# Cross attention with a gated feed-forward: key tiles in steps of three, three banks for scores

### Which function is being tuned?

```python
# x (4, 512, 512), ctx (4, 1601, 512), 16 heads of 32
def mha(q, k, v):                       # q = layernorm(x), k = v = ctx
    scores = einsum('bhqd,bhkd->bhqk', qh, kh) / sqrt(32)
    causal = ki <= qi + (1601 - 512)
    attn = softmax(where(causal, scores, -10000.0), axis=-1)
    return einsum('bhqk,bhkd->bhqd', attn, vh)
x = x + tanh(g_xattn) * mha(layernorm(x), ctx, ctx)
h = silu(layernorm(x) @ w_gate) * (layernorm(x) @ w_up)      # inner width 2048
x = x + tanh(g_ffn) * keep_2_largest_of_each_4(h) @ w_down
```

### What does the change do?

Periods have five steps of three, three, three, two and two tiles instead of seven. `ps_m` becomes the third score bank; the maxima's rows and the turned outputs go into the output bank that is idle at that time (turned outputs into its second half). In the last pair, which has no chunks to compute, scores go round six banks instead of four. Up to two of a step's chunks come before the values and the others after them, where before it was all but one before. Two chunks of the third pair move forward into the first part.

```diff
+S_BANKS = 3
-    JOIN_STEP = 5
-    TURN_O_STEP, ADD_STEP, STATS_STEP, ROW_STEP = 3, 3, 4, JOIN_STEP
-    CHUNKS_AT = [3, 2, 2, 2, 2, 0, 3]
+    PAIR_STEPS = [[0, 1, 2], [3, 4, 5], [6, 7, 8], [9, 10], [11, 12]]
+    JOIN_STEP = 3
+    TURN_O_STEP, ADD_STEP, STATS_STEP, ROW_STEP = 1, 1, 2, JOIN_STEP
+    CHUNKS_AT = [4, 3, 3, 0, 4]
+    CHUNKS_SECOND = [4, 4, 4]
+    SECOND_EARLY = 2
...
-        ps_s = [es.enter_context(nc.psum_tensor(f"ps_s{i}", [P, 512], F32)) for i in range(2)]
+        ps_s = [es.enter_context(nc.psum_tensor(f"ps_s{i}", [P, 512], F32)) for i in range(S_BANKS)]
-        ps_m = es.enter_context(nc.psum_tensor("ps_m", [P, 512], F32))
+        ps_m = ps_s[S_BANKS - 1]
...
-            if u == PAIRS - 1 and kt % 4 >= 2:
-                return ps_max[kt % 4 - 2]
-            return ps_s[exp_of(u, kt % 4 if u == PAIRS - 1 else kt) % 2]
+            if u == PAIRS - 1:
+                n = kt % (S_BANKS + M_BANKS)
+                return ps_max[n - S_BANKS] if n >= S_BANKS else ps_s[exp_of(u, n) % S_BANKS]
+            return ps_s[exp_of(u, kt) % S_BANKS]
+
+        def row_bank(u):
+            return ps_m if u <= 1 else unit_bank(u - 2)
...
-                o = ps_m[:, 0:QT * P].rearrange(...)
+                o = unit_bank(u)[:, SQ:SQ + QT * P].rearrange(...)
...
-                elif e >= 2:
-                    pe.wait_ge(exp_done, e - 3 if u == PAIRS - 1 and kt >= 4 else e - 1)
+                else:
+                    banks = S_BANKS + M_BANKS if u == PAIRS - 1 and kt >= S_BANKS else S_BANKS
+                    pe.wait_ge(exp_done, e - banks + 1)
...
             def turn_o(u):
                 pe.wait_ge(o_copied, u + ALONE)
-                pe.wait_ge(row_copied, min(u + 1 + ALONE, UNITS))
-                if u >= 1:
-                    pe.wait_ge(x_added, u)
+                bank = unit_bank(u)[:, SQ:]
...
-                for step, tiles in enumerate(STEPS):
+                for step, tiles in enumerate(PAIR_STEPS):
...
-                    for pair, i in chunks[:-1]:
+                    for pair, i in chunks[:2]:
                         score_max(pair, i)
                     if step == TURN_O_STEP:
                         turn_o(u - 1)
...
-                    for pair, i in chunks[-1:]:
+                    for pair, i in chunks[2:]:
                         score_max(pair, i)
...
-            values(PAIRS - 1, KT - 1)
+            for kt in PAIR_STEPS[-1]:
+                values(PAIRS - 1, kt)
```

More of the change, by code:

```diff
@@ L96, in build @@
     STEPS = [list(range(kt, min(kt + 2, KT))) for kt in range(0, KT, 2)]
-    JOIN_STEP = 5
-    TURN_O_STEP, ADD_STEP, STATS_STEP, ROW_STEP = 3, 3, 4, JOIN_STEP
-    COPY_O_TILE, ROW_TILE = 1, STEPS[ROW_STEP][-1]
-    CHUNKS_AT = [3, 2, 2, 2, 2, 0, 3]
+    PAIR_STEPS = [[0, 1, 2], [3, 4, 5], [6, 7, 8], [9, 10], [11, 12]]
+    JOIN_STEP = 3
+    TURN_O_STEP, ADD_STEP, STATS_STEP, ROW_STEP = 1, 1, 2, JOIN_STEP
+    COPY_O_TILE, ROW_TILE = 1, PAIR_STEPS[ROW_STEP][-1]
+    CHUNKS_AT = [4, 3, 3, 0, 4]
+    CHUNKS_SECOND = [4, 4, 4]
+    SECOND_EARLY = 2
     EARLY_CHUNKS = sum(CHUNKS_AT[JOIN_STEP:])
@@ L105, in build @@
     AHEAD = NCH + M_BANKS
-    ALONE_AT = [[1, 1, 1, 1, 2, 2, 1], [2, 2, 2, 2, 1, 0, 0]]
-    ALONE_ROW = (4, JOIN_STEP)
+    ALONE_AT = [[1, 1, 1, 1, 2, 2, 1], [2, 2, 2, 2, 1, 0, SECOND_EARLY]]
+    ALONE_ROW = (4, 5)
     CHUNKS_ALONE = {}
-    left = [(0, i) for i in FIRST_ORDER[AHEAD:]] + [(1, i) for i in range(2 * NCH)]
+    left = [(0, i) for i in FIRST_ORDER[AHEAD:]] + [(1, i) for i in range(2 * NCH)] + [(2, i) for i in range(SECOND_EARLY)]
     for hh in range(ALONE):
@@ L115, in build @@
     for u in range(1, PAIRS):
-        left = [(u + 1, i) for i in range(EARLY_CHUNKS if u >= 2 else 0, 2 * NCH)] if u + 1 < PAIRS else []
+        left = [(u + 1, i) for i in range(EARLY_CHUNKS if u >= 2 else SECOND_EARLY, 2 * NCH)] if u + 1 < PAIRS else []
         for step in range(JOIN_STEP):
-            some = CHUNKS_AT[step] if u >= 2 else -(-len(left) // (JOIN_STEP - step))
+            some = (CHUNKS_AT if u >= 2 else CHUNKS_SECOND)[step]
             CHUNKS_OF[u, step], left = left[:some], left[some:]
@@ L122, in build @@
         left = [(u + 2, i) for i in range(EARLY_CHUNKS)] if 1 <= u < PAIRS - 2 else []
-        for step in range(JOIN_STEP, len(STEPS)):
+        for step in range(JOIN_STEP, len(PAIR_STEPS)):
             CHUNKS_OF[u, step], left = left[:CHUNKS_AT[step]], left[CHUNKS_AT[step]:]
@@ L242, in build @@
         ps_max = [es.enter_context(nc.psum_tensor(f"ps_max{i}", [P, 512], F32)) for i in range(M_BANKS)]
-        ps_s = [es.enter_context(nc.psum_tensor(f"ps_s{i}", [P, 512], F32)) for i in range(2)]
+        ps_s = [es.enter_context(nc.psum_tensor(f"ps_s{i}", [P, 512], F32)) for i in range(S_BANKS)]
         ps_o = [es.enter_context(nc.psum_tensor(f"ps_o{i}", [P, 512], F32)) for i in range(2)]
-        ps_m = es.enter_context(nc.psum_tensor("ps_m", [P, 512], F32))
-        ps_gate, ps_up, ps_down, ps_turn = ps_max[:2], ps_s, ps_o + [ps_m], [ps_max[2], ps_m] + ps_o
+        ps_m = ps_s[S_BANKS - 1]
+        ps_gate, ps_up, ps_down, ps_turn = ps_max[:2], ps_s[:2], ps_o + [ps_m], [ps_max[2], ps_m] + ps_o
         DOWN = [(ps_down[0], 0, 0, D, 0), (ps_down[1], 1, 0, D, 0)]
@@ L616, in copy_row @@
                 act.activation(q_stack[3 * HD:3 * HD + 1, 2 * u:2 * u + 2, :],
-                               ps_m[3 * HD:3 * HD + 1, :].rearrange("p (h q) -> p h q", h=2), ACT.Copy
+                               row_bank(u)[3 * HD:3 * HD + 1, :].rearrange("p (h q) -> p h q", h=2), ACT.Copy
                                ).then_inc(row_copied, 1)
@@ L832, in add_attention @@
             def add_attention(u):
-                o = ps_m[:, 0:QT * P].rearrange("p (t w) -> p t w", t=QT)[:, :, 0:2 * 64].rearrange(
+                o = unit_bank(u)[:, SQ:SQ + QT * P].rearrange("p (t w) -> p t w", t=QT)[:, :, 0:2 * 64].rearrange(
                     "p t (h w) -> p t h w", h=2)
@@ L891, in _ @@
             for u in range(1, PAIRS):
-                for step, tiles in enumerate(STEPS):
+                for step in range(len(PAIR_STEPS)):
                     if step == JOIN_STEP and u + 1 < PAIRS:
@@ L1053, in max_row @@
                         at = SQ * hh + P * t
-                        last = pe.matmul(ps_m[3 * HD:3 * HD + 1, at:at + P], neg_max[:, hh, t:t + 1],
+                        last = pe.matmul(row_bank(u)[3 * HD:3 * HD + 1, at:at + P], neg_max[:, hh, t:t + 1],
                                          ident_b[:, :], start=True, stop=True)
@@ L1109, in score @@
                 bank = score_bank(u, kt)
-                if u == PAIRS - 1 and kt in (2, 3):
+                if u == PAIRS - 1 and S_BANKS <= kt < S_BANKS + M_BANKS:
                     pe.wait_ge(max_read, 2 * NCH * PAIRS)
-                elif e >= 2:
-                    pe.wait_ge(exp_done, e - 3 if u == PAIRS - 1 and kt >= 4 else e - 1)
+                else:
+                    banks = S_BANKS + M_BANKS if u == PAIRS - 1 and kt >= S_BANKS else S_BANKS
+                    pe.wait_ge(exp_done, e - banks + 1)
                 for hh in range(2):
@@ L1156, in turn_o @@
                             at = P * t + 64 * hh
-                            last = pe.matmul(ps_m[:, at:at + VW], o[:, P * t:P * t + P], merge[0:64 + VW, :],
+                            last = pe.matmul(bank[:, at:at + VW], o[:, P * t:P * t + P], merge[0:64 + VW, :],
                                              start=True, stop=True)
                         continue
-                    last = pe.transpose(ps_m[:, P * t:P * t + 64 + VW], oT[:, P * t:P * t + P],
+                    last = pe.transpose(bank[:, P * t:P * t + 64 + VW], oT[:, P * t:P * t + P],
                                         ident[0:64 + VW, 0:64 + VW])
@@ L1227, in _ @@
                     if step >= 1:
-                        for kt in STEPS[step - 1]:
+                        for kt in PAIR_STEPS[step - 1]:
                             values(u, kt)
@@ L1232, in _ @@
                     else:
-                        for kt in STEPS[-1]:
+                        for kt in PAIR_STEPS[-1]:
                             values(u - 1, kt)
-                    for pair, i in chunks[-1:]:
+                    for pair, i in chunks[2:]:
                         score_max(pair, i)
```

### What does the profiler show before the change?

The page is one execution under the profiler, slowest core; times in us unless marked ns, Lnnn a source line. Parts: engine busy times, 40 slices in busy tenths (PEclk is TensorE's granted clock), DMA queues, the critical chain, the costliest instruction groups (busy, mean ns, idle before and its releaser), DMA issues.

```text
span 208.9 us, 3840 instructions; the slowest of 8 cores (206.0 to 208.9 us)
## 1 busy us (share of the span) xinstructions
PE 201.6 (97%) x1420; PEld 143.1 (68%) x1420; DVE 126.2 (60%) x333; ACT 130.6 (63%) x263; POOL 79.8 (38%) x66
## 2 busy tenths in 40 slices
PE   5999999999999999999999999899999999999994
PEld 2455555565666566566665666389999989988884
DVE  2747877547775776658666502756584296486732
ACT  2169977796965986757758697067475916963200
POOL 8299878395772095542424427000101100110000
PEclk9999999999999999999999999999999999999999
DMA  6999866999399799985600000650599999099102
GB/s 143 238 237 351 219 130 129 226 290 294 129 200 226 180 278 307 245 235 170 256 3 0 0 3 0 188 218 0 146 278 217 268 289 217 3 193 174 35 0 100
DMA packets 7898, 35.58 MB, mean 170 GB/s; under 512 B 1468, under 2 KB 2876, under 8 KB 5704
## 3 DMA queue, kind: packets, MB, share of 16 engines
q1 hardware_dynamic: 6584, 29.58, 50.2%
q0 software_dynamic: 720, 5.24, 13.0%
q10 hardware_dynamic: 576, 0.53, 1.0%
HBM read 28.69 MB, written 0.52 MB: 140 GB/s over the span
## 4 chain that ended last, share of the span: by engine, by line
PE 72%; DMA 10%; DVE 7%; SPq 4%; ACT 4%; issue 1%; ACTq 0%
PE ps_o L1140 18%; PE ps_max L1045 12%; PE ps_o L1286 10%; PE ps_s L1119 9%; PE ps_o L1167 7%; DMA w_early_raw<-w_down 6%; PE ps_max L1269 6%; PE ps_s L1269 6%; SPq L447 4%; DMA k_raw<-k 3%; ACT w_early_hi L682 1%; PE ps_max L1119 1%; ACT w_early_lo L685 1%; PE ps_m L1054 1%; PE ps_s L1129 1%
## 5 line engine op out<-in xcount | busy, mean ns | idle before, releaser
L811 DVE TENSOR_REDUCE max_part<-ps_max 128x1 f32<-128x512 f32 (+1 forms) x80 | 49.3, 646 | 18.0 <-PE ps_max L1045 17.4
L727 ACT ACTIVATE probs<-ps_s 128x512 f32<-128x512 f32 (+4 forms) x85 | 41.7, 530 | 19.8 <-PE ps_s L1129 9.6
L1045 PE MATMUL ps_max<-k_stack,q_stack 96*128 96x512 f32 (+2 forms) x112 | 44.6, 422 | 0.1
L1140 PE MATMUL ps_o<-probs,v_ones 128*33 128x256 f32 (+4 forms) x364 | 42.7, 353 | 0.0
L390 POOL TENSOR_TENSOR k_stack<-k_raw,k_stack 32x512 fp32r<-32x512 f32 (+4 forms) x25 | 31.4, 1274 | 12.3 <-ACT k_stack L610 12.2
L1045 PEld LDWEIGHTS ps_max<-k_stack,q_stack 96*128 96x128 f32 x112 | 20.2, 189 | 16.2 <-issue 7.5
L1140 PEld LDWEIGHTS ps_o<-probs,v_ones 128*33 128x33 f32 (+1 forms) x364 | 17.1, 110 | 16.2 <-issue 4.2
L1119 PE MATMUL ps_s<-q_stack,k_stack 97*128 97x256 f32 (+4 forms) x170 | 27.1, 275 | 0.7 <-ACT probs L727 0.5
L494 POOL TENSOR_TENSOR w_early_lo<-w_early_raw,w_early_hi 128x512 fp32r<-128x512 f32 x16 | 20.3, 1277 | 18.3 <-ACT w_early_hi L682 18.3
L1119 PEld LDWEIGHTS ps_s<-q_stack,k_stack 97*128 97x128 f32 (+1 forms) x170 | 24.0, 185 | 4.0 <-ACT probs L727 2.2
L682 ACT ACTIVATE w_early_hi<-w_early_raw 128x512 fp32r<-128x512 f32 x32 | 20.0, 626 | 1.2 <-DMA w_early_raw<-w_down 1.2
(11 more groups left out here) (165 smaller groups left out, 399.9 us busy)
## 6 DMA issues: line engine op xcount, KB each, us to landing
k_raw<-k SPq DMA_DIRECT2D x8, 600.8 KB, 9.9
w_early_raw<-w_down SPq DMA_DIRECT2D x4, 1024.0 KB, 12.9
w_early_lo<-w_down POOLq DMA_DIRECT2D x4, 1024.0 KB, 10.8
v_ones<-v SPq DMA_DIRECT2D x4, 858.0 KB, 12.5
k_stack<-kT_hi SPq DMA_DIRECT2D x16, 200.2 KB, 5.1
w_early_raw<-w_gate SPq DMA_DIRECT2D x2, 1024.0 KB, 12.4
w_early_raw<-w_up SPq DMA_DIRECT2D x2, 1024.0 KB, 15.0
kT_raw<-kT SPq DMA_DIRECT2D x2, 801.0 KB, 8.3
```

Source lines behind the costliest of these rows:

```text
L727: act.activation(probs[0:K, e % P_RING, :, q0:SQ], score_bank(u, kt)[0:K, :].rearrange("p (h q) -> p h q", h=2)[:, :, q0:SQ], ACT.Exp, sca ...
L811: dve.tensor_reduce(part, bank[:, 0:w], AX.X, ALU.max).then_inc(max_read, 1)
L1045: pe.matmul(bank[:, 0:w], q_stack[0:3 * HD, 2 * u + hh, P * t:P * t + P], k_stack[0:3 * HD, slot(2 * u + hh), a:a + w], start=True, stop=T ...
L1140: last = pe.matmul(unit_bank(u)[64 * hh:64 * hh + VW, q0:SQ], v_ones[0:K, g % 2, kt, 2 * (u % 2) + hh, 0:VW], probs[0:K, e % P_RING, hh, q ...
```

### How long did it take before?

| what | value |
|---|---|
| time, median of 3 (lowest to highest) | 210.18 us (209.66 to 210.85) |
| profiled execution: its time, span of the slowest core | 210.68 us, 208.9 us |
| TensorE matmul (PE) busy | 201.6 us, 97% |
| VectorE (DVE) busy | 126.2 us, 60% |
| ScalarE (ACT) busy | 130.6 us, 63% |
| GpSimd (POOL) busy | 79.8 us, 38% |
| mean granted TensorE clock, eight cores | 0.999 to 1.000 |

### What was expected?

The prediction took TensorE to bound the seven paired periods, 13.38 us each. From 210.2 us it took 4.9 for fewer switches and added 1.8 for waits: 207.1 us, range 204.9 to 209.9.

### Did it help?

Change in run time: -1.0%.

| | before | changed |
|---|---|---|
| time, median of 11 runs each | 210.27 us | 208.13 us |
| ratio, 95% interval | | 0.9895 (0.9875 to 0.9914) |
| span of the slowest core in the profiled execution | 208.9 us | 207.9 us |

The kernel became faster by 1.05%. Two of the eleven runs of the changed kernel had one core held at a lower mean clock (0.976 and 0.975, with spans of 210.5 and 211.1 us); runs like these are in the medians but not in the ratios.

The account below looks back on a forecast made before the run.

Parts of the forecast that it names:

- fewer switches on TensorE: In the seven paired periods: five switches between values and other matmuls instead of seven, saving 0.7 us a period, 4.9 over seven.
- The size of a switch: On TensorE: leaving the values costs about 0.20 us, entering them about 0.15; two of each saved give 0.7 us a period.
- the 0.20 us row: In TensorE's chain before: a 512-wide chunk inside a run takes 0.20 to 0.23 us, against 0.43 straight behind the values.
- Reading the idle 0.4 us of the chunks' weight load as the price of the switch: Chunks' weight load: idle 1.8 us a period in pieces of about 0.4, a switch's price, not a wait for VectorE.
- What VectorE and ScalarE take back: In each paired period: waits of the chunks and the third score tile give back 0.25 us, 1.8 in all.
- VectorE's work in a period: Fourteen reads of maxima at 0.65 us each, the add, the statistics and the join: about 9.9 us.
- three or four waits of 0.1 to 0.25 us: Chunks behind attention's add wait a quarter microsecond; step 1's first chunks and the third score tile 0.1 to 0.2 each.
- the third score tile behind the copy of the outputs: Third score tile of a step: waits 0.1 to 0.2 us behind the copy of the outputs.
- ScalarE's pauses matter no more than before: In the paired periods: the freed bank lets scores run three tiles ahead, so ScalarE's pauses add nothing; no size given.

### Why was the prediction right, and by how much its terms were off?

The prediction was 207.1 us and faster; the measured time is 208.13 us, inside its range of 204.9 to 209.9, and the gain is 1.05% where 1.5% was forecast.

**The main cause: fewer switches on TensorE.** The forecast said that TensorE bounds the seven paired periods, and that going from values to other matmuls and back costs it time in which nothing streams; five such switches instead of seven would bring the gain. That holds. With the new banks but the seven steps of before, the kernel took 210.02 us against 210.05 (ratio 0.9993, 0.9977 to 1.0009) with an unchanged period of 13.38 us. With the waits of the new order taken away (VectorE reading half of each chunk, the copy of the outputs behind the third exponential), the period is 12.81 us. The same half reads in the kernel before leave it at 13.38 us. So the new steps are worth 0.57 us a period when nothing waits, and the banks alone bring no gain that the time shows. The order of the chunks was changed together with the steps and was not run by itself; that the switches are the cause rests also on where the 0.57 us went, in the next paragraph.

**The size of a switch** was read as 0.20 us out of the values and 0.15 into them, 0.7 us a period. By kinds, the values fell by 0.25 us (0.13 each) and the chunks, where nothing waits, by 0.38 (0.19 each), that is 0.63 in all; the whole period fell by 0.57, as rounded pieces add up to 0.04 too much in the kernel before and the other kinds rose by about 0.02. This term was too large by 0.13 us a period, 0.9 us over seven. One of its readings was wrong without doing harm: the 0.20 us row that it took for a 512-wide chunk inside a run is a chunk of 322 columns, and those of 512 take 0.23 to 0.24 us.

**Reading the idle 0.4 us of the chunks' weight load as the price of the switch** and not as a wait for VectorE was right: with the reads halved in the kernel before, the chunk behind the values still took 0.43 us and the period 13.38.

**What VectorE and ScalarE take back** was put at 0.25 us a period, 1.8 in all. Measured: 0.27 us (13.08 less 12.81). The size came out right and the places only partly, so there is luck in it. VectorE's work in a period was also put too high, at 9.9 us where the trace of the kernel before has 8.97 us busy, since not all chunks are 512 wide. The loss was counted as three or four waits of 0.1 to 0.25 us, the largest behind the add of attention. In the trace nearly all of it is one: behind the last two, short tiles of a pair (their values take 0.36 us), TensorE comes back for a maximum bank before VectorE has read three chunks. The chunks there take 0.78 us, and 0.55 with the reads halved. Beside it runs the wait for the third exponential, which the forecast did name (the third score tile behind the copy of the outputs). They are not added: halving the reads alone only moved the 0.2 us from the chunks to the scores (13.01 us a period), and only with the copy moved too did both go.

**"ScalarE's pauses matter no more than before"** is the step that failed. In the full periods the only new one is the copy of the outputs just named, whose 0.2 us run beside the wait for VectorE. But at the start of the first paired period a key load lands late on some cores, ScalarE stands for it before it can round that key tile, and with three tiles in a step TensorE now needs the exponential behind that stand one step sooner: it stood 1.4, 1.2 and 0.7 us on three cores and 0.3 us on the other five, against 0.5 us on two cores of the kernel before and no listed stand on its other six. In the changed kernel the clock of the first two fell to 1.2 GHz for about three microseconds, and so did that of one of the five with 0.3 us. The three cores with the fall were the slowest (207.9, 207.4 and 205.8 us, the other five 203.7 to 205.4). With ScalarE's eight roundings in that period moved one tile later, no core of nine runs had a fall, where five of nine had one before that move, and the time was 207.5 us. Since the ratios' intervals overlap, the 0.4 to 0.6 us that this cost is an estimate from the medians, and which stand lets the clock fall stays open. In one later period the third bank went the other way and took up 0.36 us of a long rounding, which was not forecast either.

**The sum.** Forecast: 4.9 us gained and 1.8 given back, 3.1. Measured in the full periods and taken for all seven: 7 x 0.57 = 4.0 gained and 7 x 0.27 = 1.9 given back, 2.1 us, and the time fell by 2.14. That this agrees so closely is in part luck, since the bank's 0.36 us and the estimated cost of the clock roughly cancel. The spans of the cores bear this out: they averaged 207.2 us over 24 runs of the kernel before, and over the nine runs in the changed kernel's ratio 204.8 us where no clock fell, 2.4 us less, near 2.1 and 0.36 together, and 206.6 us on the seven cores with a clock of 0.992. And with half reads in both kernels and the copy moved, where neither of the waits is left, the times were 209.65 and 205.33 us, 4.3 us apart in one run each (7 x 0.57 + 0.36 = 4.35).

### What carries over to other kernels?

On a TensorE-bound loop that mixes kinds of matmul, count the changes of kind and price one from the chain (the same matmul just behind a change and inside a run); longer runs of one kind are then worth that price times the changes saved, less what the engines that read the banks can't follow (here 0.27 of 0.57 us). A releaser named in front of an idle time that is equally long every time is to be doubted: shorten what it names, and see whether the time moves. And where waits run down side by side, taking one away shows only the next, so a null result of one such test is no proof that the first wait was free.

### What did the runs show of the hardware that was not expected?

- A switch from the values (33 columns of weights, at column offsets 0 and 64) to a chunk with 128 columns leaves the weight load idle for 0.41 us, with VectorE's reads whole as with half of each, and costs 0.19 to 0.20 us of TensorE's stream. Why is not shown. Inside a run such a load costs little: in the changed kernel the two loads of two chunks (0.31 us from 84.77) start under score matmuls in flight until 85.04. The Trainium skill, "TensorE: Matmul & The Clock Gate", section "The mechanism", says that a weight load is pulled ahead of matmuls in flight if it goes to another row group or to the background weight buffer; the overlap inside a run, on the same rows, agrees with the second, and what holds the load back at a switch no run here shows.
- Core 5 of the changed kernel had its clock fall to 1.2 GHz though its longest listed stand there was 0.3 us, while 0.5 us on two cores of the kernel before, 0.7 us on core 6 of the changed kernel and 0.9 us on a core of the changed kernel with half reads left the clock at 1.00. Whether a fall comes is thus not told by the longest stand alone.
